# Wider value matmuls in a graph-attention and mixture-of-experts kernel

## The edit

A value matmul of head `hd` now moves up to 132 columns of `h`, from the head's first column on: its own 33 and those of the heads that follow, then the attention columns and the next graph's. Only at the end of the group's `h` does it become narrower (99 and 66 columns for the last two heads of the fourth graph). It writes all of them to PSUM; only the first 33 are meant, and the heads that follow overwrite the rest. The two graphs of a bank stand 256 columns apart, and VectorE reads them there. As the columns can reach into the next graph's, the first head waits for both halves of `h`. Two bursts of five matmuls that kept TensorE busy in the first group are gone.

```diff
+    OUT = 2 * P
...
                 pe.wait_ge(pT_made, u + 1)
+                values = h[q % HN][:].rearrange("p t n -> p (t n)")
                 for t in range(T):
                     if hd == 0 and t % 2 == 0:
-                        pe.wait_ge(h_made, 2 * q + t // 2 + 1)
+                        pe.wait_ge(h_made, 2 * (q + 1))
                         if q >= 1:
                             pe.wait_ge(outn_made, 2 * (q - 1) + t // 2 + 1)
-                    at = (t % 2 * H + hd) * HD1
-                    last = mm(pv_ps[t // 2][:, at:at + HD1], pT[hd % 2][:, t, :], h[q % HN][:, t, hd * HD1:(hd + 1) * HD1],
+                    first = t * HS + hd * HD1
+                    wide = min(H * HD1, T * HS - first)
+                    at = t % 2 * OUT + hd * HD1
+                    last = mm(pv_ps[t // 2][:, at:at + wide], pT[hd % 2][:, t, :], values[:, first:first + wide],
                               start=True, stop=True)
                 last.then_inc(pv_done, 1)
...
                 last.then_inc(h_done, 1)
-                if q == 0:
-                    spin(5)
...
-                whole = [pv_ps[i][:, 0:2 * H * HD1].rearrange("p (t h n) -> p t h n", t=2, h=H) for i in range(2)]
+                whole = [pv_ps[i][:].rearrange("p (t n) -> p t n", t=2)[:, :, 0:H * HD1].rearrange("p t (h n) -> p t h n", h=H)
+                         for i in range(2)]
```

## The program it belongs to

```python
def gnn(x, adj, W, att_src, att_dst):            # x: layernorm of the input
    h = einsum('blc,oc->blo', x, W)              # split into 4 heads of 32
    e = leaky_relu(sum(h * att_src) + sum(h * att_dst).T, 0.2)
    alpha = softmax(where(adj, e, finfo.min))
    return einsum('bhij,bhjd->bhid', alpha, h)
def ffn(x, ...):                                 # x: layernorm again
    probs = softmax(x @ gate_w + gate_b)
    # the two best of 8 experts, weighted by probs
    return sum(cw[e] * (gelu(x @ W1[e] + b1[e]) @ W2[e] + b2[e]))
x = x + gnn(layernorm(x), adj, ...)
x = x + ffn(layernorm(x), ...)
```

## The kernel as it stood

| | |
|---|---|
| time, median of 3 runs | 600.53 us (600.15 to 601.68) |
| profiled execution | 602.39 us, span 600.6 us |
| PE busy | 503.3 us (84%) |
| DVE busy | 323.8 us (54%) |
| ACT busy | 287.2 us (48%) |
| POOL busy | 257.1 us (43%) |
| value matmuls (L629) | 512 passes, 112.3 us, mean 385 ns |
| transposes of `p` (L614) | 256 passes, 69.0 us, mean 425 ns |
| chain that ended last | PE 68%, issue 11%, POOL 7%, ACT 5%, DVE 4% |

### Its profile

One profiled execution on the slowest core, in us unless ns is written; L12 is line 12 of the kernel. 1 busy time (PEld: TensorE's weight loads), 2 busy tenths in 40 slices (PEclk: granted clock), 3 DMA queues, 4 the chain that ended last, 5 costly groups with the idle time before them and its releaser, 6 DMA issues.

```text
span 600.6 us, 12917 instructions
## 1 busy us (share of the span) xinstructions
PE 503.3 (84%) x3141; PEld 447.6 (75%) x3165; DVE 323.8 (54%) x1774; ACT 287.2 (48%) x873; POOL 257.1 (43%) x309
## 2 busy tenths in 40 slices
PE   6598898898898898898898899416699999999995
PEld 3386787786786786786787689305599999999995
DVE  4344364563553653654554555854756666666553
ACT  2355535535634644644554555103256556566553
POOL 4101220531522522523513414665774777775443
PEclk9655555555555555555555555557799999999999
DMA  8401101101101101100000000111221111111110
GB/s 261 128 16 41 40 0 41 61 15 45 59 11 51 59 11 50 61 5 16 21 6 16 20 2 20 35 50 45 60 61 32 58 58 54 57 58 41 34 33 28
DMA packets 17351, 26.43 MB, mean 44 GB/s; under 512 B 5632, under 2 KB 10112, under 8 KB 17280
## 3 DMA queue, kind: packets, MB, share of 16 engines
q0 software_dynamic: 6144, 13.64, 7.3%
q1 hardware_dynamic: 10704, 11.82, 6.2%
q10 hardware_dynamic: 432, 0.13, 0.1%
HBM read 16.67 MB, written 8.91 MB: 43 GB/s over the span
## 4 chain that ended last, share of the span: by engine, by line
PE 68%; issue 11%; POOL 7%; ACT 5%; DVE 4%; DMA 2%; SPq 1%; DVEq 1%; POOLq 0%; ACTq 0%
PE bank L629 16%; PE bank L614 10%; PE bank L749 8%; PE bank L644 7%; PE bank L760 7%; PE bank L601 6%; POOL out L429 5%; PE bank L662 4%; ACT p L473 3%; PE bank L598 3%; PE bank L712 2%; PE bank L655 2%; POOL rows_by_pair L382 2%; PE bank L740 1%; ACT xn2T L447 1%
## 5 line engine op out<-in xcount | busy, mean ns | idle before, releaser
L867 DVE CUSTOM_DVE_ANT_0 z<-bank,w 128x128 f32<-128x128 f32 x256 | 59.0, 287 | 120.7 <-ACT w L461 120.7
L629 PEld LDWEIGHTS bank<-h,pT 128*128 128x128 f32 x512 | 117.1, 334 | 0.0
L749 PE MATMUL bank<-x_all,WS 128*128 x620 | 104.7, 293 | 9.3 <-issue 5.3
L629 PE MATMUL bank<-h,pT 128*128 128x33 f32 x512 | 112.3, 385 | 0.0
L614 PE MATMUL bank<-ident,p 128*128 128x128 f32 x256 | 69.0, 425 | 37.9 <-ACT p L473 37.9
L545 ACT ACTIVATE gT<-bank,WS 128x128 f32<-128x128 f32 x310 | 90.8, 372 | 18.7 <-PE bank L749 18.5
L760 PE MATMUL bank<-experts,gT 128*128 x620 | 96.7, 280 | 0.0
L749 PEld LDWEIGHTS bank<-x_all,WS 128*128 128x128 f32 x620 | 84.4, 198 | 13.3 <-issue 8.5
L1150 DVE SCALAR_TENSOR_TENSOR XR<-bank,XR 128x128 f32 x155 | 54.4, 351 | 68.5 <-PE bank L761 62.6
L388 POOL TENSOR_SCALAR var_eps<-R 128x4 f32<-128x4 f32 x16 | 3.7, 232 | 204.3 <-DVE R L840 204.3
L473 ACT ACTIVATE p<-z,nmax 128x128 f32<-128x128 f32 x256 | 81.3, 394 | 10.8 <-DVE nmax L867 10.8
(11 more groups left out here) (138 smaller groups left out, 703.9 us busy)
## 6 DMA issues: line engine op xcount, KB each, us to landing
x_all<-in_x SPq DMA_DIRECT2D x16, 256.0 KB, 2.6
xT<-in_xT SPq DMA_DIRECT2D x16, 256.0 KB, 2.9
experts<-in_w SPq DMA_DIRECT2D x2, 1024.0 KB, 8.5
adj_all<-in_adj SPq DMA_DIRECT2D x16, 64.0 KB, 2.8
rows_by_pair<-R,slot_i POOLq DMA_INDIRECT x64, 2.3
XR<-rows_by_pair,row_at POOLq DMA_INDIRECT x64, 2.5
out<-XR POOLq DMA_INDIRECT x64, 2.3
experts<-b_parts SPq DMA_DIRECT2D x24, 0.2 KB
```

The source lines that it names most:

```text
L629: last = mm(pv_ps[t // 2][:, at:at + HD1], pT[hd % 2][:, t, :], h[q % HN][:, t, hd * HD1:(hd + 1) * HD1], start=True, stop=True)
L749: last = mm(up_ps[u % UPS][:, i * P:(i + 1) * P], WS[u % RING][:, i * P:(i + 1) * P], tile, start=True, stop=True)
L867: last = dve.tensor_tensor_reduce(z[i][:, t, :], e_ps[i][:, t * P:(t + 1) * P], w[i][:, t, :], -1.0, FAR, ALU.add, ALU.min, nmax[i][:, t:t ...
```

## Timing with the edit

New time over old: 0.8744, so faster.

The kernel takes 525.07 us (median of 4 runs, 523.26 to 526.7) against 600.34 us before: the ratio is 0.8744, 95% interval 0.8707 to 0.8781. The profiled execution took 524.16 us, its span is 522.4 us.

The account below looks back on a forecast made before the run. TensorE at the 0.50 clock was taken to bound the attention stage. A gain of 16 x 4 = 64 us from the groups and perhaps 2 us from the bursts led to a forecast of 538 us, range 490 to 619.

Parts of the forecast that it names:

- the clock would rise for part of every group: Attention stage: wide value passes between 128-column transposes give dense runs of several microseconds, lifting the clock from 0.50 in each group.
- the transposes help to raise it: Attention stage: 128-column transposes before and after the wide passes count towards the dense runs that raise the clock; no separate size.
- The price of a wide pass at the low clock: Attention stage's 512 value passes: 132 columns cost 224 to 254 ns, 29 to 59 more each, 15 to 30 us in all.
- The time of a group: Attention stage: about 19 us a group of four graphs instead of about 23, 16 x 4 = 64 us less.
- something else then sets the pace: Attention stage: TensorE's 21 us falls towards 12, beneath VectorE's 12.8; handoffs between engines then set about 19 us a group.
- The fuller wait for h: Value passes: waiting for both halves of h costs nothing, since h is two units older.
- The bursts: First group: dropping the two bursts of matmuls gives back perhaps 2 us at the start.
- The other side: Attention stage: transposes and pauses do not sustain the clock, it stays at 0.50, about 618 us; slower was given 0.35.

## Afterwards

### Why the prediction was right, and where a term was off

**Main cause.** With the wider value matmuls TensorE's clock stands at 2.4 instead of 1.2 GHz during most of each group, in a stage where TensorE set the pace. With the passes put back to 33 columns and everything else of the change kept, the kernel took 600.42 us and the clock stood at 0.50 as before. With six more matmuls of 248 columns in each unit and the value passes left at 33, the clock still rose, in some groups to 1.00, and the time fell to 570.8 us. With widths of 132, 99, 66 and 33 columns for the four heads, groups of the same work took 17.36 us at a mean clock of 0.86 and 23.21 us at 0.50, where a group of the kernel before took 22.89. So the gain is the clock's, and the width is the means.

**That the clock would rise for part of every group** was right. From 98 us on a group ran at a mean clock of 0.67 to 0.90 in place of 0.50. The prediction argued from a row of the expert stage of the kernel before: there the clock had risen about 414 us, behind some four microseconds of unbroken 128-column matmuls. In the attention stage it rises in the same way, about 134.3 us for example, behind transposes, wide values and scores in one row. Whether the transposes help to raise it, as the prediction assumed, is not shown: no run took them away. The Trainium skill ("TensorE: Matmul & The Clock Gate", Part 4, PE-mode transpose) says that the full clock "doesn't engage" for transposes. Here the four transposes of a unit take 0.61 us at the higher level and 1.06 at the lower, in a stream that they share with matmuls: they run at the higher level once it is there, and no run shows them by themselves.

**The busy share was no guide to the clock.** In the kernel before, TensorE shows as busy 20.87 of 24 us at 0.50 and, in the stretch below, nearly all the time, also at 0.50 (stretch and its length in us; busy time and count of TensorE, its weight loads, VectorE, ScalarE, GpSimd; clock, DMA share, GB/s):

```profile
30.00:40.00 10.00, 9.64 (x52) 8.01 (x52) 4.45 (x30) 5.61 (x15) 0.00 (x0) 0.50 0.07 24
```

A pass of 33 columns counts as busy for 385 ns on average, while such passes start 195 ns apart at the low level and passes of 132 columns only 220 ns apart: the busy time tells little of the columns that move. The Trainium skill (same page, "What's actually happening") says that the engine's recent activity sets the clock gate and that only two levels exist. The trace agrees on the two levels: whole groups stand at 0.50 or at 1.00, and the means between are mixtures.

**The price of a wide pass at the low clock** was put at 29 to 59 ns more than the 195 ns of a narrow one, and was less. In the chain that ended last (start, us, what), before and after, eight passes at the low level take:

```profile
200.62 1.55 PE bank L629 x8
...
118.95 1.76 PE bank L633 x8
```

That is 194 and 220 ns each, about 25 ns more. That step, taken between the 128-column transposes (212 ns) and the 160-column passes (308 ns), was too dear. With widths of 132, 99, 66 and 33 columns a group at 0.50 took 23.21 us, only 0.32 us over the 22.89 of before.

**The time of a group** was the term that was mis-sized most: "about 19 us", a gain of 4 us in each of 16 groups, 64 us. Measured are 17.49 us against a mean of 22.15, 4.66 us over 15 groups, 70.0 us, and another 6.6 us at the two ends of the attention stage. The sum itself is off as well: 600.5 less 64 and less 2 for two dropped bursts is 534.5, not 538. So of the 13 us by which 538 was too high, 3.5 come from the adding up and the other 9.4 from what the groups and the ends gained beyond the terms. The 19 us was a guess between VectorE's 12.8 and the 23 us of before, with no row of a group at the high clock behind it; that it came as near as 1.5 us is luck in part.

**That something else then sets the pace** was right in part. The prediction let TensorE's busy time fall beneath VectorE's and the handoffs between the engines set the time of a group. TensorE did not fall beneath VectorE: in a group at 0.90 it is busy 13.05 of 16.71 us, VectorE 12.52. But the handoffs count for far more: of the chain that ended last TensorE holds some 20.3 us of a group of 22.88 before (from 189.30 us), and 9.8 of 16.71 in that group after (from 135.56 us), where ScalarE holds 5.1. TensorE's wait for ScalarE's exp grew from 37.2 us (20 to 349 us, before) to 49.8 us (20 to 300 us, after). In the run with the extra matmuls, four groups in a row at a clock of 1.00 took 17.05 us each with TensorE busy 13.99: its clock is at the top there, and in most of the other three microseconds it waits, 2.41 of them for one exp.

**The small terms.** The fuller wait for h cost nothing that can be measured, as was forecast, and neither did the new places in PSUM, which the prediction does not name: with narrow passes and both kept, the ratio to the kernel before is 1.0012 (0.9992 to 1.0032). The bursts were put at 2 us of gain. No such gain shows: with them back, the new kernel took 525.29 us (523.3 to 530.21) against 525.07, a spread too wide for 2 us, and the run with narrow passes, which lacks them too, was no faster than the kernel before.

**The other side** (the clock stays down, 618 us) named the right hinge but too high a price: 25 ns on 512 passes is 13 us, which makes 613 us. That is an estimate; no run held all the wide passes at the low clock.

**Open** is why one group gets 0.90 and the next 0.77 with the same work. It follows a pattern (with 132, 99, 66 and 33 columns the four clocks 0.50, 0.67, 0.81 and 0.86 repeat), but no run took the pattern apart.

### What to carry to other kernels

Where a stage is bound by TensorE and its granted clock stands at half, look at how many columns its matmuls move; their busy share was no guide here. Float32 passes of 33 columns started 195 ns apart at the low clock and 132 columns cost only 25 ns more, so columns that are overwritten later or never read were nearly free and bought the clock. Check by undoing the width alone, and by streaming the same columns elsewhere. And see how long it lasts: with wide passes in the first half of the groups only, the gain ended at the first 2.41 us wait after the switch, and a group took 22.88 us again in place of 17.23.

### What the runs showed of the hardware that was not expected

Useless work made the kernel faster: 384 extra matmuls whose results nobody reads took it from 599.89 to 570.8 us (one run).

The clock level can hold for several groups or be lost in each, with the same work. With the extra matmuls the clock stayed at 1.00 from 165 to 233 us, across the 2.41 us wait for exp in every group, while groups of the same work earlier and later ran at 0.64 and took 23.6 us in place of 17.05. In the new kernel the clock was lost at the same wait, at 131 us for example. Four transposes behind the wait, with the extra matmuls and in the new kernel (start, us, what, in brackets the wait):

```profile
178.67 0.65 PE L614 MATMUL bank<-ident,p 128*128 128x128 f32 x4 [2.41 <-ACT p L473]
...
131.04 1.11 PE L615 MATMUL bank<-ident,p 128*128 128x128 f32 x4 [2.41 <-ACT p L474]
```
